# Weight parts copied two quarters ahead, unit 0 in round 8, 71 units, ScalarE's second-choice copy and a two-row bias

## Chip, core and metric

The kernel runs on one core of a Trainium2 chip. The metric is the device time of one execution in microseconds, as the median of several executions. Engines are PE (TensorE), DVE (VectorE), ACT (ScalarE), POOL (GpSimd) and SP (SyncE, which here only issues DMAs). Each engine runs its own list of instructions in order and waits on semaphores.

## What is computed

The input x is 32 sequences of 256 tokens with 128 features, 8192 tokens in all. The reference, cut to what matters:

```python
# block 1: a recurrence over the tokens of each sequence
h = layernorm(x) @ B_w.T                      # per token
state = tanh(exp(-min(A, 10)) * state + h_t)  # 256 steps in order
x = x + layernorm(states @ Wo.T + bo)
# block 2: mixture of experts, 2 of 8 for each token
xn = layernorm(x)
top_v, top_i = top_k(xn @ gate_w.T, 2); probs = softmax(top_v)
y_e = (silu(xn @ wg[e].T) * (xn @ wu[e].T)) @ wd[e].T   # I = 512
x = x + layernorm(sum over the two experts of prob * y_e)
```

## The kernel before

**Rounds.** The 256 steps of the recurrence are 16 groups (`NG`) of 16 steps. The kernel is written as 22 rounds (`NG + LAST`); in rounds 0 to 15 one group of steps runs, each step one DVE instruction (`drive`, L1226) and one Tanh on ACT (`hid`, L932), each waiting for the other. A round c also carries, for groups before it: the output product with `Wo` and the bias (L790, L793, group c-1), the sum into X (`add_x`, group c-2), the second layer norm (group c-3), its transposes and gate logits and the largest two (group c-4), and ranks, positions and the scatter (group c-5). A round is cut into four quarters of four steps; DVE's and ACT's other work stands between the steps, in an order written out by hand in the two `in_round` functions.

**Sorting by expert.** POOL scatters each token's normalised row twice, once per chosen expert, to `x_sorted` in DRAM (L554, 8 indirect DMAs per group). A row is taken from tile `xr`, whose second half is a copy of the first with another probability; `second_rows` (L1360) makes this copy on DVE after step 9. A unit is 256 sorted rows of one expert. There are MT = 2*8192/256 + 8 = 72 units in the code. Which rows and expert a unit has stands in a table that is filled in five parts as counts become final (`table_holds`, `table_rows`, `table_made`; `COUNTED`, `FIRST`); the first part, for units 0 to 3, is made in round 8. The engines read four experts at a time from it with a register load (`experts_of`, at L280).

**A unit.** SP loads its rows (L453) into one of six buffers. PE transposes them (L653), ACT and DVE split them into a high and a low part (L910, L1132). Each unit has two halves m = 2n and 2n+1; for a half ACT makes the high part of 512 weight columns (`part_high`, `w_hi`, L925), DVE the low part (`part_low`, `w_lo`, L1149), in WB = 3 buffers each. `part_high` for half m stands in the quarter of half m-1, as `part_low` does. PE multiplies gate and up (L664 to L666, 24 matmuls a unit), ACT takes Silu (`act_m`, L904), DVE multiplies (`hidT`, L1125), PE multiplies down for the unit before (L692, 16 matmuls a unit), DVE scales (`y_out`, L1156), SP stores to `y_sorted` (L461). Between them SP clears parts of `y_sorted` (`clear`, two per unit).

**Where units run.** `turn_of` gives rounds 9 to 21 two units each, 26 in all, a half per quarter (R0 = 9, UPR = 2). Units 26 to 71 run after the rounds (`alone`, FIRST_ALONE = 26).

**The end.** POOL gathers the two rows of each token, 8 indirect DMAs a group (L584, `gather`), waiting for the store of the last unit that holds rows of that group. `mix` adds them (L592), DVE and ACT take statistics (`SQUARES_AT`), POOL takes powers (`POWERS`, L599 and L615), DVE finishes (`FINISH_AT`, L1505, eight instructions for a pair of groups over two units), SP writes out (`OUT_AT`). The last group is mixed by DVE (L1554) after the last unit's `y_copy`.

The weights and the bias are prepared at the start and in rounds 2 to 7. The bias is added to the product with `Wo` by two matmuls of one row each, high and low part (L790).

## Time and profile before

| what | us |
|---|---|
| median of three executions (574.71 to 576.1) | 576.03 |
| the profiled execution's own time | 575.24 |
| its span, first to last instruction | 572.9 |
| PE busy | 488.6 (85%) |
| DVE busy | 447.3 (78%) |
| ACT busy | 340.9 (60%) |
| POOL busy | 336.4 (59%) |
| mean granted TensorE clock | 0.933 of full speed |

The first Tanh of the recurrence starts at 22.05 us. Rounds 8, 9 and 10 start at 112.99, 125.42 and 147.43 us (first Tanh of each), the recurrence ends at 251.5 us, units run alone from about 337 us, and the last `y_out` is written at 561.63 us. Busy time of an engine counts overlapping ends of its instructions twice, so neighbouring instructions start a little closer together than their durations say.

### The profile page before, as it was taken

The numbers are of one execution on the slowest core, as the hardware profiler recorded it, in microseconds if no ns is written. First come the engines' busy times: TensorE is split into PE (matmuls) and PEld (weight loads), VectorE is DVE, ScalarE is ACT, GpSimd is POOL, SyncE is SP. The second block draws the span as 40 slices with busy tenths as digits, with TensorE's granted clock in tenths as the row PEclk, the third lists the DMA queues.
The fourth block names the chain that finished last, engine by engine and source line by source line (L and its number), as shares of the span: only waits on it lengthen the run. The fifth ranks groups of instructions, "written<-read, shape, count | busy, mean of one in ns | idle before, by whom it ended". The sixth has DMA issues, their size and how long they took to land.

```text
span 572.9 us, 14314 instructions
## 1 busy us (share of the span) xinstructions
PE 488.6 (85%) x3795; PEld 452.1 (79%) x3795; DVE 447.3 (78%) x1728; ACT 340.9 (60%) x1043; POOL 336.4 (59%) x342
## 2 busy tenths in 40 slices
PE   1478686749989899889999989999999999899992
PEld 1256464538878798779999989999999999899991
DVE  4688567767889789888988887777777787988885
ACT  2699877656667666666654344555455666555541
POOL 4233227773555655467767105777887747757762
PEclk9868789767989999899999999999999999999996
DMA  9605447556736554276778733333333323244334
GB/s 197 142 1 172 161 130 222 188 202 241 248 127 221 208 200 160 101 256 237 272 259 286 221 104 94 106 105 93 103 99 102 100 62 103 82 143 139 116 102 133
DMA packets 65600, 89.32 MB, mean 156 GB/s; under 512 B 8937, under 2 KB 39922, under 8 KB 65522
## 3 DMA queue, kind: packets, MB, share of 16 engines
q1 hardware_dynamic: 57330, 71.55, 39.3%
q0 software_dynamic: 8192, 16.86, 10.0%
q8 instruction: 33, 0.54, 0.4%
q14 instruction: 45, 0.37, 0.2%
HBM read 28.52 MB, written 59.85 MB: 154 GB/s over the span
## 4 chain that ended last, share of the span: by engine, by line
PE 54%; DVE 21%; ACT 9%; issue 7%; POOL 2%; DVEq 1%; DMA 1%; ACTq 1%; POOLq 0%; SPq 0%
PE ps L692 16%; PE ps L664 10%; PE ps L665 9%; PE ps L666 9%; DVE w_lo L1149 4%; DVE drive L1226 3%; DVE hidT L1125 2%; PE ps L653 2%; ACT w_hi L925 2%; PE ps L793 2%; ACT act_m L904 2%; ACT hid L932 2%; DVE st L1314 1%; POOL x_sorted L554 1%; PE ps L790 1%
## 5 line engine op out<-in xcount | busy, mean ns | idle before, releaser
L664 PE MATMUL ps<-xeT_hi,w_hi 128*128 128x256 f32 x576 | 180.1, 313 | 24.4 <-ACT act_m L904 11.8
L665 PE MATMUL ps<-xeT_lo,w_hi 128*128 128x256 f32 x576 | 165.0, 286 | 0.0
L666 PE MATMUL ps<-xeT_hi,w_lo 128*128 128x256 f32 x576 | 164.9, 286 | 0.0
L554 POOL DMA_INDIRECT x_sorted<-xr,pos x128 | 129.3, 1010 | 56.8 <-issue 34.0
L692 PE MATMUL ps<-Wd,hidT 128*128 x1152 | 153.4, 277 | 0.2
L692 PEld LDWEIGHTS ps<-Wd,hidT 128*128 128x128 f32 x1152 | 141.7, 193 | 1.2 <-issue 0.7
L664 PEld LDWEIGHTS ps<-xeT_hi,w_hi 128*128 128x128 f32 x576 | 111.5, 194 | 29.2 <-issue 20.8
L904 ACT ACTIVATE act_m<-ps 128x512 f32<-128x512 f32 x144 | 85.6, 595 | 77.2 <-PE ps L666 77.2
L1125 DVE TENSOR_TENSOR hidT<-act_m,ps 128x512 f32<-128x512 f32 x144 | 98.5, 684 | 39.1 <-ACT act_m L904 31.1
L1149 DVE TENSOR_TENSOR w_lo<-W,w_hi 128x512 fp32r<-128x512 f32 x144 | 107.5, 746 | 24.3 <-ACT w_hi L925 21.3
L665 PEld LDWEIGHTS ps<-xeT_lo,w_hi 128*128 128x128 f32 x576 | 111.7, 194 | 0.0
L666 PEld LDWEIGHTS ps<-xeT_hi,w_lo 128*128 128x128 f32 x576 | 111.2, 193 | 0.0
L584 POOL DMA_INDIRECT H<-y_sorted,pos x64 | 64.2, 1003 | 52.3 <-issue 47.1
L932 ACT ACTIVATE hid<-drive 128x32 f32<-128x32 f32 x256 | 58.6, 229 | 57.4 <-DVE drive L1226 55.4
L925 ACT CAST w_hi<-W 128x512 fp32r x144 | 89.0, 618 | 5.2 <-PE ps L666 3.0
L1226 DVE SCALAR_TENSOR_TENSOR drive<-hid,decay 128x32 f32<-128x32 f32 x255 | 63.4, 249 | 22.1 <-ACT hid L932 19.8
L910 ACT CAST xeT_hi<-ps 128x256 fp32r<-128x256 f32 x72 | 26.5, 369 | 55.2 <-PE ps L653 54.8
L566 POOL TENSOR_TENSOR rs<-ve,half 128x8 f32<-128x8 f32 (+1 forms) x17 | 28.4, 1673 | 47.2 <-DVE ve L1326 34.7
L535 POOL TENSOR_TENSOR rs<-ve,half 128x4 f32<-128x4 f32 x16 | 16.1, 1008 | 34.9 <-DVE ve L1080 34.9
L584 POOL DMA_INDIRECT hid<-y_sorted,pos x32 | 30.5, 953 | 9.8 <-issue 9.8
L584 POOL DMA_INDIRECT tmp<-y_sorted,pos x32 | 30.5, 952 | 9.8 <-issue 9.8
L1132 DVE TENSOR_TENSOR xeT_lo<-ps,xeT_hi 128x256 fp32r<-128x256 f32 x72 | 30.2, 419 | 7.3 <-ACT xeT_hi L910 7.1
(163 smaller groups left out, 704.6 us busy)
## 6 DMA issues: line engine op xcount, KB each, us to landing
y_sorted<-zero SPq DMA_DIRECT2D x64, 512.0 KB, 4.5
stage_in<-x_sorted SPq DMA_DIRECT2D x72, 129.0 KB, 2.4
y_sorted<-y_out SPq DMA_DIRECT2D x72, 128.0 KB
X<-in_L_attn_x_dram SPq DMA_DIRECT2D x16, 256.0 KB, 7.3
out_dram<-H SPq DMA_DIRECT2D x32, 128.0 KB
stage_in<-in_L_ffn_wg_dram SPq DMA_DIRECT2D x8, 256.0 KB, 4.5
stage_in<-in_L_ffn_wu_dram SPq DMA_DIRECT2D x8, 256.0 KB, 3.3
stage_in<-in_L_ffn_wd_dram SPq DMA_DIRECT2D x8, 256.0 KB, 3.1
```

The source lines that it names most:

```text
L554: pool.indirect_dma_start(out=x_sorted, out_offset=bass.IndirectOffsetOnAxis(ap=pos[:, w, GT * g + k:GT * g + k + 1], axis=0), in_=xr[:, g ...
L584: pool.indirect_dma_start(out=to, out_offset=None, in_=y_sorted, in_offset=bass.IndirectOffsetOnAxis(ap=pos[:, w, GT * g + k:GT * g + k + ...
L664: pe.matmul(acc, hi, xeT_hi[:, m // 2 % 2, :], start=True, stop=False)
L665: pe.matmul(acc, hi, xeT_lo[:, m // 2 % 2, :], start=False, stop=False)
L666: last = pe.matmul(acc, lo, xeT_hi[:, m // 2 % 2, :], start=False, stop=True)
L692: last = pe.matmul(ps[:, y_bank(n), a * D:(a + 1) * D], hidT[:, at[0], at[1]:at[1] + P], Wd[:, bass.ds((listed[n] * IC + i) * D, D)], star ...
L904: act.activation(act_m[:, m % 2, :], ps[:, gate_bank(m), :], ACT.Silu).then_inc(silu_ok, 1)
L925: act.copy(w_hi[:, m % WB, :], part_of(m, listed[n])).then_inc(part_hi, 1)
L932: act.activation(hid[:, u, at_step(s):at_step(s) + NB], drive[:, s % 2, :], ACT.Tanh).then_inc(h_ok, 1)
L1125: dve.tensor_tensor(hidT[:, m % 4, :], act_m[:, m % 2, :], ps[:, up_bank(m), :], ALU.mult).then_inc(hid_ok, 1)
L1149: dve.tensor_tensor(w_lo[:, m % WB, :], part_of(m, listed[n]), w_hi[:, m % WB, :].bitcast(F32), ALU.subtract).then_inc(part_lo, 1)
L1226: dve.scalar_tensor_tensor(out=dst, in0=before, scalar=decay[:, 0:1], in1=hid[:, u, at_step(s):at_step(s) + NB], op0=ALU.mult, op1=ALU.add ...
```

## The change

- Two quarters: `part_high` for half m stands in the quarter of half m-2. `w_hi` gets four buffers (WH = 4), `w_lo` stays at three (WL = 3). The copy also waits for `part_lo`, since a buffer is read by DVE. `part_low` stays where it is.
- Unit 0 runs in the second half of round 8 (R0 = 8, `AHEAD_OF`), units 1 and 2 in round 9, and so on; FIRST_ALONE is 27. The first part of the table is made at the end of round 7, from step 12 on, instead of in round 8. `part_high(0)`, `part_high(1)` and `part_low(0)` stand after steps 4 and 5 of round 8.
- 71 units (MU = MT - 1) are run instead of 72. The 256 rows of `y_sorted` that unit 71 would write are written with zeros at the end.
- `second_rows` is moved from DVE, after step 9, to ACT, after step 5.
- The bias has its high and low part on two rows and is added by one matmul. Two more DVE instructions prepare it.
- `SQUARES_AT`, `FINISH_AT`, `OUT_AT` and `POWERS` are changed, a pair of groups is finished about one unit earlier; the seventh pair is finished within the loop of units. The statistics of group 14 come before the last `y_copy`.

```diff
-    XB, YB, WB, PACK = 6, 2, 3, 4
+    MU = MT - 1
+    XB, YB, WH, WL, PACK = 6, 2, 4, 3, 4
-    R0, UPR = 9, 2
+    R0, UPR = 8, 2
+    AHEAD_OF = UPR * R0 + 1
-    SQUARES_AT = (50, 52, 54, 56, 58, 62, 67)
-    FINISH_AT = (58, 60, 62, 64, 66, 69)
+    SQUARES_AT = (50, 52, 54, 56, 58, 62, 65)
+    FINISH_AT = (57, 59, 61, 63, 65, 67, 69)
-    OUT_AT = (64, 66, 68, 70, 74, 77)
+    OUT_AT = (63, 65, 67, 69, 71, 73, 76)
-    POWERS = {9: (0, 1), 10: (2, 3), 11: (4,), 13: (5,), NG - 1: (6,)}
+    POWERS = {9: (0, 1), 10: (2, 3), 11: (4,), 13: (5,), 14: (6,)}
         def turn_of(c, q):
-            return UPR * (c - R0) + q // 2 if c >= R0 else None
+            n = UPR * c + q // 2 - AHEAD_OF
+            return n if n >= 0 else None
# PE, in_round
+                if table_at(c - 1) == 0:
+                    table_rows(0)
                 turn(turn_of(c, 0), 0)
-                    for h in range(2):
-                        pe.matmul(tiles4(ps, 3 - u), ones_r[:], bo_parts[:, h:h + 1, :].broadcast_to([1, GT, D]),
-                                  start=h == 0, stop=False)
+                    pe.matmul(tiles4(ps, 3 - u), ones_r[:], bo_parts[:].broadcast_to([2, GT, D]), start=True, stop=False)
# ACT, part_high
-                    wait_for(act, u_mm, m - WB + 1)
-                    act.copy(w_hi[:, m % WB, :], part_of(m, listed[n])).then_inc(part_hi, 1)
+                    wait_for(act, u_mm, m - WH + 1)
+                    wait_for(act, part_lo, m - WH + 1)
+                    act.copy(w_hi[:, m % WH, :], part_of(m, listed[n])).then_inc(part_hi, 1)
# ACT, in_round
-                            part_high(2 * n + half + 1)
+                            part_high(2 * n + half + 2)
+                def second_rows():
+                    if valid(c - 4):
+                        g = c - 4
+                        act.wait_ge(l2_x, GT * (g + 1))
+                        act.copy(xr[:, g % 3, 1, :, 0:D], xr[:, g % 3, 0, :, 0:D]).then_inc(rows_ok, 1)
                 step(4)
+                if c == R0:
+                    part_high(0)
+                    part_high(1)
                 step(5)
+                second_rows()
# ACT, units alone
-                part_high(2 * n + 1)
+                part_high(2 * n + 2)
                 silu(2 * n)
-                part_high(2 * n + 2)
+                part_high(2 * n + 3)
# DVE, bias
+            dve.tensor_scalar(bo_low[:], bo_low[:], ident[0:2, 1:2], None, ALU.mult).then_inc(bo_ok, 1)
+            dve.wait_ge(bo_ok, 7)
+            dve.scalar_tensor_tensor(out=bo_parts[:, 0, :], in0=bo_high[:].bitcast(F32), scalar=ident[0:2, 0:1],
+                                     in1=bo_low[:], op0=ALU.mult, op1=ALU.add).then_inc(bo_ok, 1)
# DVE, in_round
                 step(5)
+                if c == R0:
+                    part_low(0)
-                second_rows()
                 step(12)
                 add_x(2)
+                if table_at(c) == 0:
+                    table_holds(0, STEPS_OF[0])
                 step(15)
+                if table_at(c) == 0:
+                    table_made(0)
```

## Rows read from the trace of the kernel before

**Rows 1.** Busy time of each engine by stage: start:end, length, then engines, clock, DMA.

```profile
113.00:125.42 12.42, 7.52 (x40) 5.45 (x38) 9.94 (x67) 7.21 (x31) 9.76 (x11) 0.65 0.40 136
125.42:147.43 22.01, 17.86 (x116) 16.09 (x117) 15.98 (x76) 13.76 (x45) 11.13 (x11) 0.73 0.79 282
147.43:251.50 104.07, 91.09 (x705) 82.79 (x704) 88.12 (x423) 67.11 (x245) 59.49 (x55) 0.95 0.51 177
251.50:337.00 85.50, 82.11 (x723) 78.14 (x721) 73.35 (x299) 45.45 (x105) 47.75 (x45) 1.00 0.72 245
...
337.00:545.00 208.00, 203.21 (x1732) 201.61 (x1733) 162.67 (x332) 115.72 (x290) 146.11 (x140) 1.00 0.36 103
```

**Rows 2.** Waits of DVE, ACT and PE, 147.4 to 251.5: us in total, times, longest.

```profile
DVE w_lo L1149 <- ACT w_hi L925: 10.3, 14, 1.6
...
ACT w_hi L925 <- PE ps L666: 3.0, 3, 1.1
...
PE ps L664 <- ACT act_m L904: 10.8, 10, 2.6
```

**Rows 3.** Timeline of ACT and DVE in round 11: start, duration, instruction, [idle before].

```profile
170.44 0.62 ACT L925 CAST w_hi<-W 128x512 fp32r x1
...
171.33 0.69 DVE L1149 TENSOR_TENSOR w_lo<-W,w_hi 128x512 fp32r<-128x512 f32 x1 [0.58 <-ACT w_hi L925]
```

**Rows 4.** Groups of instructions by line: busy us, mean ns, idle before.

```profile
L1365 DVE COPY xr<-xr 128x512 f32<-128x512 f32 x16 | 7.0, 438 | 0.0
L925 ACT CAST w_hi<-W 128x512 fp32r x144 | 89.0, 618 | 5.2 <-PE ps L666 3.0
```

**Rows 5.** The chain that ended last, in order of time: start, us, what.

```profile
15.90 0.29 DVE bo_row L1109
...
31.20 1.22 PE ps L790 x2
...
67.59 1.15 PE ps L790 x2
...
78.60 0.72 PE ps L790 x2
```

**Rows 6.** Timeline of DVE at step 7 of round 8.

```profile
118.69 0.16 DVE L1294 SCALAR_TENSOR_TENSOR nmr<-mv,rs 128x4 f32<-128x4 f32 x1 [0.76 <-POOL rs L566]
```

**Rows 7.** First load of a unit, its transposes, ACT's register load (min/median/max ns).

```profile
120.45 0.38 SPq L453 DMA_DIRECT2D stage_in<-x_sorted  x1
...
122.99 0.66 PE L653 MATMUL ps<-ident,stage_in 128*128 128x128 f32 x2 [0.48 <-issue]
...
L280 ACTq TENSOR_LOAD <-experts x1: 1081/1081/1081, 125.4 to 125.4; - x1
```

**Rows 8.** Timeline of DVE and POOL, units alone: two units' ends, a mix.

```profile
371.81 0.42 DVE L1156 TENSOR_TENSOR y_out<-ps,stage_in 128x256 f32<-128x256 f32 x1
376.68 0.42 DVE L1156 TENSOR_TENSOR y_out<-ps,stage_in 128x256 f32<-128x256 f32 x1
...
377.79 1.31 POOL L592 TENSOR_TENSOR H<-H,hid 128x512 f32<-128x512 f32 x1
...
377.93 1.73 DVE L1149 TENSOR_TENSOR w_lo<-W,w_hi 128x512 fp32r<-128x512 f32 x1 [0.21 <-ACT w_hi L925]
```

**Rows 9.** PE's waits for DVE, 337 to 545.

```profile
PE ps L664 <- DVE w_lo L1149: 4.7, 6, 1.7
```

**Rows 10.** Timeline of DVE and POOL at the end: unit 67, last gather, last mix.

```profile
544.57 0.39 DVE L1156 TENSOR_TENSOR y_out<-ps,stage_in 128x256 f32<-128x256 f32 x1
545.23 1.27 POOL L592 TENSOR_TENSOR H<-H,tmp 128x512 f32<-128x512 f32 x1 [1.70 <-DMA tmp<-y_sorted,pos]
548.74 0.96 POOL L584 DMA_INDIRECT H<-y_sorted,pos  x1 [2.23 <-DMA y_sorted<-y_out]
...
557.80 0.94 POOL L584 DMA_INDIRECT tmp<-y_sorted,pos  x1 [0.30 <-issue]
...
564.75 0.69 DVE L1554 TENSOR_TENSOR H<-H,tmp 128x512 f32<-128x512 f32 x1
```

More of the change, by code:

```diff
@@ L135, in build @@
         W = sb("W", [P, E * IC * 2 * P])
-        w_hi, w_lo = sb("w_hi", [P, WB, 512], F32R), sb("w_lo", [P, WB, 512], F32R)
+        w_hi, w_lo = sb("w_hi", [P, WH, 512], F32R), sb("w_lo", [P, WL, 512], F32R)
         Wd = sb("Wd", [P, E * IC * P])
@@ L292, in unit_exists @@
         def unit_exists(n):
-            return not isinstance(n, int) or 0 <= n < MT
+            return not isinstance(n, int) or 0 <= n < MU
         def in_rounds(eng, body):
@@ L472, in _ @@
             sp.wait_ge(w_t, NW)
-            for n in range(MT):
+            for n in range(MU):
                 if n >= XB:
@@ L484, in _ @@
                     store_out(OUT_AT.index(n))
-            for n in range(MT, MT + XB):
+            for n in range(MU, MU + XB):
                 store_rows(n - XB)
+                if n == MU + XB - 1:
+                    sp.dma_start(y_sorted[ROWS - UR:ROWS, :].rearrange("(p a) d -> p (a d)", a=2), zero[:, 0:2 * D]
+                                 ).then_inc(y_st[MU % YB], 16)
                 if n in OUT_AT:
@@ L662, in glu @@
                     cols = slice((2 * k + which) * P, (2 * k + which + 1) * P)
-                    hi, lo = w_hi[:, m % WB, cols], w_lo[:, m % WB, cols]
+                    hi, lo = w_hi[:, m % WH, cols], w_lo[:, m % WL, cols]
                     pe.matmul(acc, hi, xeT_hi[:, m // 2 % 2, :], start=True, stop=False)
@@ L832, in in_round @@
                               start=True, stop=True).then_inc(cn_mm, 1)
-                if table_at(c - 1) is not None and table_at(c - 1) < NF - 1:
+                if table_at(c - 1) is not None and 0 < table_at(c - 1) < NF - 1:
                     table_rows(table_at(c - 1))
@@ L866, in _ @@
             pe.wait_ge(x1_ok, GT * NG)
-            for n in range(FIRST_ALONE, MT + 1):
+            for n in range(FIRST_ALONE, MU + 1):
                 alone(n)
@@ L1054, in _ @@
                         squares(2 * SQUARES_AT.index(n - i) + i)
-            for g in range(2 * len(SQUARES_AT), NG):
-                squares(g)
+                if n == MU - 1:
+                    squares(NG - 2)
+            squares(NG - 1)
         @block.vector
@@ L1147, in part_low @@
                     dve.wait_ge(part_hi, m + 1)
-                    wait_for(dve, u_mm, m - WB + 1)
-                    dve.tensor_tensor(w_lo[:, m % WB, :], part_of(m, listed[n]), w_hi[:, m % WB, :].bitcast(F32),
+                    wait_for(dve, u_mm, m - WL + 1)
+                    dve.tensor_tensor(w_lo[:, m % WL, :], part_of(m, listed[n]), w_hi[:, m % WH, :].bitcast(F32),
                                       ALU.subtract).then_inc(part_lo, 1)
@@ L1403, in in_round @@
                 one_hot()
-                if table_at(c - 1) is not None and table_at(c - 1) < NF - 1:
+                if table_at(c - 1) is not None and 0 < table_at(c - 1) < NF - 1:
                     table_holds(table_at(c - 1), STEPS_OF[table_at(c - 1)])
@@ L1424, in in_round @@
                 step(8)
-                if table_at(c - 1) is not None and table_at(c - 1) < NF - 1:
+                if table_at(c - 1) is not None and 0 < table_at(c - 1) < NF - 1:
                     table_made(table_at(c - 1))
@@ L1506, in finish, with spread_one, finish_one @@
                                                  in1=X[:, j, :], op0=ALU.mult, op1=ALU.add).then_inc(f_ok, 1)
+            def spread_one(g):
+                dve.bn_stats(fst[:, g, :], H[:, GT * g, :]).then_inc(f_st, 1)
+                dve.wait_ge(f_st, g + 1)
+                dve.bn_aggr(fmv[:, g, :], fst[:, g, :]).then_inc(f_mv, 1)
+                dve.wait_ge(f_mv, g + 1)
+                dve.tensor_scalar(fv[:, GT * g:GT * g + 1], fmv[:, g, 1:2], EPS, None, ALU.add).then_inc(f_ve, 1)
+                dve.wait_ge(f_sq, (GT - 1) * (g + 1))
+                dve.tensor_scalar(fv[:, GT * g + 1:GT * (g + 1)], sq[:, GT * g + 1:GT * (g + 1)], 1.0 / D, EPS,
+                                  ALU.mult, ALU.add).then_inc(f_ve, 1)
+            def finish_one(g):
+                dve.wait_ge(f_rs, NG // 2 + g - NG + 2)
+                for j in range(GT * g, GT * (g + 1)):
+                    dve.scalar_tensor_tensor(out=H[:, j, :], in0=H[:, j, :], scalar=fr[:, j:j + 1], in1=X[:, j, :],
+                                             op0=ALU.mult, op1=ALU.add).then_inc(f_ok, 1)
             for n in range(FIRST_ALONE, TURNS):
```

61 lines of the change are left out of this document (20 added, 41 removed).

## The prediction

> **What bounds the kernel now.** I read the busy time by stage first, then who waits for whom in each stage, then the timeline of the stages that are not plain. The stages have different bounds. In rounds 10 to 15 (104 us for six rounds) no engine is full: PE is busy 91.1 us and DVE 88.1 us [rows 1]. The bound is the chain of steps, Tanh on ACT and `drive` on DVE, with the other work of both engines in between. DVE waits there 10.3 us in 14 pieces for `w_hi`, and PE 10.8 us for Silu, which is itself tied to a step [rows 2]. In rounds 16 to 21 and while the units run alone PE is the bound: 82.1 of 85.5 us and 203.2 of 208 us [rows 1], a unit alone takes 376.68 - 371.81 = 4.87 us [rows 8]. Round 8 is set by POOL: at step 7 DVE waits 0.76 us for POOL's power [rows 6], which stands behind POOL's eight scatters. Round 9 is 22.0 us long against 17.3 us for a round of the next six (104.07/6): there the first unit fills the pipeline. The last 28 us are a chain from unit 67's `y_out` over the gather of the last group to the last outputs [rows 10].
>
> **The change part by part.** All against the profiled execution's 575.24 us (span 572.9, 2.3 around it); the median, 576.03, is 0.8 above it, and I make no correction for that.
>
> *Bias.* Four pairs of bias matmuls stand on the chain that ended last: 1.22, 1.15, 0.72 [rows 5] and one more of 1.15 like the second. One of two matmuls goes: half of 4.24, 2.1 us off. Two DVE instructions come into the preparation, at 0.29 at most each by the nearest row of that kind [rows 5], and neighbours overlap: 0.4 on. Sum -1.7; bounds +0.4 (weights or POOL fill the hole) and -2.1.
>
> *Second rows on ACT.* DVE loses 0.44 us per round (neighbours overlap: 0.35 of it counts); ACT gets a copy from and to SBUF with 512 elements, which by ACT's `w_hi` costs 0.62 [rows 4]. It stands behind step 5, while DVE makes `w_lo` (0.69, [rows 3]) before it can run the next `drive`, so ACT's 0.62 is covered; if that cover is gone it is 0.62 a round on the chain. In rounds 4 to 8 I cost it at nothing, since POOL sets the pace.
>
> *Table in round 7, unit 0 in round 8.* The table's work only moves from round 8 to the end of round 7 (about 1.4 us on DVE), and POOL's power in round 8 comes no earlier or later for it; the 0.76 us of waiting takes the rest. Unit 0 is a new cost there. After step 4 ACT waits for the register load, 1.08 us [rows 7], then copies two parts (2 x 0.57 effective) and after step 5 the second rows; DVE has its own load in parallel and one `w_lo`. That is 2.9 us on the steps, less the slack at step 7: step 8 comes 1.7 us later, at 120.8. Its rows can't be there sooner: the scatter of group 2 is issued to 117.0 and lands at about 119, SP then needs 1 us to read the row and issue, and load to transposes took 122.99 - 120.45 = 2.5 us [rows 7]. So the transposes are at 122.6, both parts of the rows split at 124.1, and step 9 comes at 124.3, not at 120.3. The next three steps hold the first gate product, unit 1's rows and the first Silu; the same three in round 9 took 4.6 us. Then a quarter with a half unit, 4 to 4.3. Round 8 ends near 134.0 instead of 125.4. Round 9 now has no fill and the gain of the next paragraph: 17.3 less 1.3 = 16.0. It ends at 150.0 instead of 147.4: +2.6 us. Bounds: 0 (if the fill hides behind POOL) and +6 (if rows land later: SP's clears take 79% of the DMA engines in the first round with units [rows 1], and these clears too are moved to round 8).
>
> *Two quarters ahead, rounds 10 to 15.* DVE no longer waits for `w_hi`: in round 11 ACT's copy starts at 170.44 behind step 4, and `w_lo` stands 0.58 us idle until it is done [rows 3]. All of it is 10.3 us [rows 2]; the second rows give 6 x 0.35 = 2.1 more. Against it: ACT's and DVE's register loads now lie in different quarters, where before one hid the other; for each four units, three times here, that puts about 0.7 back: +2. Left is 10.4. What is late next: ACT's Tanh, which stands behind the same 0.6 us copy and ends when `w_lo` ends; and PE, which has 13 us of room in 104 and waits for Silu in 10.8 of it. The added wait for `part_lo` is for a part made two quarters before and costs nothing. The wait for PE's `up` (3.0 us in 3 pieces, [rows 2]) asks for the same half as before, since the fourth buffer and the second quarter cancel; Tanh is queued behind it. I take two thirds: -7. Bounds: -1.5 (Tanh takes the place of the wait) and -12.
>
> *Rounds 16 to 21.* PE has 3.4 us of room in 85.5 [rows 1]: -0.5; bounds 0 and -2.
>
> *One unit fewer alone, up to unit 67.* Unit 26 moves into round 21, where the number of units per round stays: -4.9 by the pitch of [rows 8].
>
> *Lead while alone.* PE waits 4.7 us in 6 pieces for `w_lo` [rows 9]. The row beside shows why: `w_lo` takes 1.73 instead of 0.69 us while POOL mixes, and had waited 0.21 for `w_hi` [rows 8]. Only the 0.21 goes, at some five places: -1.0; bounds 0 and -4.7. The Trainium skill ("GPSIMD Engine Reference", Specifications) says that POOL shares its SBUF interface with VectorE and contends with instructions that have two SBUF inputs. `w_lo` has two, wherever its high part was made, so the page speaks against a gain from the lead; without such a rule one could book all 4.7.
>
> *The end.* The last gather starts 4.2 us after unit 67's `y_out` (548.74 - 544.57), waiting for that unit's store, so later units hold no tokens in this data. Its last DMA is issued until 558.74 and lands 1.7 later, as the gather before did: 15.9 us after unit 67. But DVE adds the last group at 564.75, 20.2 after [rows 10], since unit 71's `y_out` (561.63) and the finish of a pair of groups stand before it. With 71 units the last `y_out` is some 12 us after unit 67, and that finish is done in the loop: DVE is free when the gather lands. Off: 20.2 - 15.9 = 4.3. From that add to the end, 8.2 us, nothing changes. But the loop now finishes six pairs before unit 67 instead of five, and units with such work took 5.6 instead of 4.9 us: +1.2. POOL's power for the seventh pair moves ahead of the last gather; POOL is free at 546.5, and 1.7 us fit before 548.74. Sum -3.1.
>
> Sum: -1.7 + 2.6 - 7.0 - 0.5 - 4.9 - 1.0 - 3.1 = -15.6; 575.2 - 15.6 = **559.6 us**.
>
> **The rivals.** (A) The wait only changes its name: Tanh behind ACT's copy, or PE's Silu wait, holds the rounds where they are, and rounds 10 to 15 give 1.5 instead of 7. For it: ACT's copy and DVE's `w_lo` are almost equally long (0.62 and 0.69), so little slack is left behind the wait. Against it: DVE stood idle with its work ready. 565.1 us. (B) All of it comes: rounds 10 to 15 give 12, the fill costs nothing: 559.6 - 5.0 - 2.6 = 552.0. For it: no engine is full there. (C) The fill doesn't do what it says: rows of unit 0 or 1 land late, the steps stand still, and round 8 costs +6 with the gain of rival A: 565.1 + 3.4 = 568.5. (D) Slower than before: the granted clock. It is 1.00 in the whole stage of units alone [rows 1], where PE's 203.2 us are the time. Were denser work in rounds 10 to 21 to lower the grant there, to 0.90 say, 203.2/0.90 adds 22.6: 582.2. It decides from a mean of about 0.92 down (+17.4). Against it: rounds 16 to 21 are already 96% PE at 1.00.
>
> The clock in round 9 is 0.73, in round 10 to 15 0.95 [rows 1]. I count no gain or loss from that.
>
> **How the numbers follow.** Forecast 0.53, A 0.22, B 0.15, C 0.05, D 0.04, and 0.01 for all gains lost. The range 551.0 to 568.5 takes in A, B and C. A measurement can tell about 0.3% (1.7 us) from no change. Faster by more than that: 0.53 + 0.22 + 0.15 + 0.05 = 0.95, of which I leave 0.01 to the middle; within: 0.02; slower: 0.04.
>
> **What would show it.** Right: in rounds 10 to 15 the line of DVE's `w_lo` waiting for `w_hi` is nearly gone and a round is near 16.1 us; round 10 starts near 150; unit 67's `y_out` is some 12 us earlier and the last add stands 16 us behind it; while alone a unit is still 4.87 us and PE still waits for `w_lo` during mixes. Wrong: DVE's `drive` waits for Tanh by as much as the old wait (A); a hole of more than 4 us at step 8 of round 8 (C); a clock below 1.00 after round 15 (D); the last add still behind the last `y_out`.

## The result: 5.0 us faster, not 15.6, and the profile after

| | before | changed |
|---|---|---|
| median of four runs, us | 575.37 (574.66 to 576.10) | 570.36 (569.75 to 571.25) |
| ratio, 95% interval | | 0.9925 [0.9899, 0.9952] |
| the profiled execution's own time | 575.24 | 569.75 |
| its span | 572.9 | 567.7 |
| mean granted clock | 0.933 | 0.948 |

The changed kernel is faster by 0.75%. The forecast of 559.6 us and the upper end of its range, 568.5, both lie below the measured 570.36. (The 0.75% is the ratio's; the two medians differ by 5.0 us, 0.87%.) The two spans differ by 5.2 us, and this is what has to be told apart.

The busy time by stage, read as [rows 1] (start:end, length, then PE, PEld, DVE, ACT and POOL busy, granted clock, share of the DMA engines, GB/s). The stages are round 8, round 9, rounds 10 to 15, rounds 16 to 21, and units alone up to unit 67:

```profile
113.20:134.40 21.20, 14.96 (x70) 12.39 (x69) 12.13 (x65) 12.33 (x41) 11.61 (x12) 0.60 0.72 257
134.40:150.10 15.70, 14.82 (x125) 13.49 (x124) 14.60 (x75) 12.20 (x43) 7.60 (x8) 1.00 0.36 123
150.10:248.00 97.90, 86.75 (x702) 78.40 (x701) 86.67 (x418) 70.71 (x251) 58.66 (x54) 1.00 0.57 192
248.00:338.50 90.50, 84.25 (x725) 80.92 (x724) 73.24 (x296) 47.44 (x108) 47.27 (x45) 0.96 0.71 240
338.50:543.60 205.10, 199.24 (x1695) 197.16 (x1694) 161.38 (x332) 113.94 (x286) 150.87 (x142) 1.00 0.37 103
```

Rounds 10 to 15 are 97.9 us here against 104.07 [rows 1], round 9 is 15.7 against 22.0, and round 8 is 21.2 against 12.4. The line that doesn't fit is the fourth. PE was busy 82.11 of 85.50 us there before; now it is busy 84.25 of 90.5, so PE stands idle for 6.2 us where there had been 3.4.

I set the two traces side by side at points that both have: the first Tanh of a round, and the `y_out` of the same step of the units (unit n after, unit n-1 before, where the units of a round are meant). This gives each step of the sum its measured value:

| step | forecast | measured |
|---|---|---|
| bias, to the start of round 8 | -1.7 | +0.2 (112.99 to 113.18) |
| rounds 8 and 9 | +2.6 | +2.4 (34.44 to 36.87) |
| rounds 10 to 15 | -7.0 | -6.5 (from the start of round 10 to the last Tanh: 103.9 to 97.4) |
| rounds 16 to 20 | -0.5 | -0.4 (`y_out` of unit 24 at 314.20, that of unit 23 before at 318.50: -4.3 in all, and the three lines above make -3.9 of it) |
| the units at 315 to 343 us | not in the sum | +4.9 (`y_out` of unit 28 at 342.95, that of unit 27 before at 342.33) |
| one unit fewer alone | -4.9 | -5.15 (`y_out` of unit 27 before at 342.33, of unit 28 at 347.48) |
| lead while alone, units 28 to 50 | -1.0 | +0.1 (109.5 to 109.7) |
| units 50 to 67 | +1.2 | +3.4 (87.6 to 91.0) |
| unit 67 to the last add | -4.3 | -4.2 (20.18 to 15.95) |
| last add to the end | 0 | 0 (8.12 both) |

Two lines carry most of the error: 4.9 us around 315 us, which no step of the forecast names, and 2.2 more than forecast in units 50 to 67.

**The hole at 315 us.** SP's own waits, 296 to 330 us (us in total, times, longest), of the changed kernel:

```profile
SPq L436 <- DMA x_sorted<-xr,pos: 9.0, 1, 9.0
```

and of the kernel before:

```profile
SPq L432 <- DMA x_sorted<-xr,pos: 2.8, 1, 2.8
```

The line is the wait at the head of `clear_tail`, which SP runs when it comes to unit 28 (`TAILS_AT = 28`): it zeroes the end of each expert's rows in `x_sorted`, and so must wait until the last group's scatters have landed. The timeline around it (start, duration, instruction, [idle before and releaser]), SP, DVE and PE of the changed kernel:

```profile
303.05 0.36 SPq L465 DMA_DIRECT2D y_sorted<-y_out  x1
304.48 0.37 SPq L457 DMA_DIRECT2D stage_in<-x_sorted  x1
315.03 1.45 SPq L438 DMA_DIRECT2D x_sorted<-zero  x2
319.04 0.36 SPq L465 DMA_DIRECT2D y_sorted<-y_out  x1
...
314.20 0.42 DVE L1178 TENSOR_TENSOR y_out<-ps,stage_in 128x256 f32<-128x256 f32 x1
...
324.91 0.42 DVE L1178 TENSOR_TENSOR y_out<-ps,stage_in 128x256 f32<-128x256 f32 x1 [5.41 <-DMA y_sorted<-y_out]
...
325.69 2.07 PE L698 MATMUL ps<-Wd,hidT 128*128 x8 [3.91 <-DVE y_out L1178]
```

SP issues a load at 304.48 and then nothing until 315.03. The store of unit 23, whose `y_out` was written at 307.59, stands in the same queue behind the wait; it is issued at 319.04, since the first tails and a clear stand before it too. There are two `y_out` buffers, so DVE waits 5.41 us for that store before it can write unit 25's, and PE, which needs the PSUM bank that DVE would empty, stands 3.91 us. In the kernel before the same wait was there, 2.8 us long, and no engine waited for a store.

The hole has a second part. The windows (columns as above) ahead of it, with it, and behind it:

```profile
310.00:318.00 8.00, 7.50 (x63) 7.06 (x63) 7.36 (x32) 3.76 (x8) 1.79 (x2) 1.00 0.24 79
318.00:325.50 7.50, 3.78 (x48) 3.38 (x46) 1.88 (x4) 2.00 (x4) 0.00 (x0) 0.95 0.99 324
325.50:329.00 3.50, 3.31 (x15) 3.31 (x16) 3.13 (x15) 0.00 (x0) 0.00 (x0) 0.50 0.42 128
329.00:333.00 4.00, 4.00 (x26) 4.00 (x25) 2.98 (x7) 1.46 (x4) 0.00 (x0) 0.68 0.34 102
```

PE works through 3.8 of 7.5 us, and then the granted clock is 0.50 for 3.5 us (1.2 GHz) and 0.68 for 4 more; the eight down matmuls at 325.69 take 2.07 us. Full speed would have saved at most 3.5 x 0.50 + 4.0 x 0.32 = 3.0 us of those 7.5, an estimate. So of the 4.9 us up to 3 are the lower clock that followed the hole. The DMA engines were at 0.99 in the hole (tails, clears and loads that SP had held back come at once), and DVE went on only 5.9 us after the store was issued; that this load delayed the store's landing is likely, and no run shows it.

What moved is plain: the units moved one earlier against the rounds, and the tails moved with them, but the last group's scatters did not.

**Rounds 10 to 15.** Waits of DVE and ACT, changed kernel, 150.1 to 248.0, to be held against [rows 2]:

```profile
DVE drive L1248 <- ACT hid L939: 3.2, 14, 0.9
...
DVE w_lo L1171 <- ACT w_hi L932: 1.4, 2, 1.0
...
ACT hid L939 <- DVE drive L1248: 23.3, 40, 1.4
ACT w_hi L932 <- PE ps L672: 1.8, 2, 1.3
ACT w_hi L932 <- DVE w_lo L1171: 1.2, 1, 1.2
```

DVE's 10.3 us for `w_hi` are now 1.4, and `drive`'s wait for Tanh is 3.2 us, so the wait has not changed its name. The added wait for `part_lo` shows once, 1.2 us, where the forecast had nothing. PE's wait for Silu:

```profile
PE ps L670 <- ACT act_m L910: 8.4, 13, 1.3
```

**Round 8.** Timeline of PE and ACT from its step 8 to the first Silu, changed kernel (before: [rows 6, 7]):

```profile
120.83 0.66 PE L659 MATMUL ps<-ident,stage_in 128*128 128x128 f32 x2 [2.56 <-DMA stage_in<-x_sorted]
...
121.52 0.37 ACT L916 CAST xeT_hi<-ps 128x256 fp32r<-128x256 f32 x1 [1.99 <-PE ps L659]
...
125.13 0.69 PE L659 MATMUL ps<-ident,stage_in 128*128 128x128 f32 x2 [0.93 <-DMA stage_in<-x_sorted]
...
126.38 0.23 ACT L939 ACTIVATE hid<-drive 128x32 f32<-128x32 f32 x1
126.63 1.28 ACT L910 ACT_TABLE_LOAD   x1
127.93 0.60 ACT L910 ACTIVATE act_m<-ps 128x512 f32<-128x512 f32 x1
```

PE waits for the rows of units 0 and 1 (2.56 and 0.93 us), and ACT stands 1.99 and 2.37 us until the transposes of each are done, with Tanh queued behind. Round 8 ended at 134.4; the forecast said 134.0, with round 10 at 150.0 (measured 150.1).

### The profile page after: what moved, and what is told of

Read it like the earlier page. It is cut to its first block and busy times, and to the rows that moved or that the text cites. A ratio compares the mean times of both kernels' runs of the same rounds, so it can differ in the third digit from the quotient of the medians.

```text
span 567.7 us, 14292 instructions
## 1 busy us (share of the span) xinstructions
PE 478.8 (84%) x3737; PEld 442.4 (78%) x3737; DVE 439.6 (77%) x1708; ACT 345.9 (61%) x1054; POOL 336.9 (59%) x342
## 3 DMA queue, kind: packets, MB, share of 16 engines
q0 software_dynamic: 8192, 16.86, 10.4%
## 5 line engine op out<-in xcount | busy, mean ns | idle before, releaser
L670 PE MATMUL ps<-xeT_hi,w_hi 128*128 128x256 f32 x568 | 176.6, 311 | 18.7 <-ACT act_m L910 9.0
L671 PE MATMUL ps<-xeT_lo,w_hi 128*128 128x256 f32 x568 | 161.8, 285 | 0.0
L672 PE MATMUL ps<-xeT_hi,w_lo 128*128 128x256 f32 x568 | 161.8, 285 | 0.0
L561 POOL DMA_INDIRECT x_sorted<-xr,pos x128 | 127.6, 997 | 56.9 <-issue 34.0
L1147 DVE TENSOR_TENSOR hidT<-act_m,ps 128x512 f32<-128x512 f32 x142 | 97.4, 686 | 42.5 <-ACT act_m L910 36.6
L670 PEld LDWEIGHTS ps<-xeT_hi,w_hi 128*128 128x128 f32 x568 | 109.1, 192 | 24.0 <-issue 18.5
L1171 DVE TENSOR_TENSOR w_lo<-W,w_hi 128x512 fp32r<-128x512 f32 x142 | 105.8, 745 | 9.5 <-issue 4.3
L671 PEld LDWEIGHTS ps<-xeT_lo,w_hi 128*128 128x128 f32 x568 | 109.4, 193 | 0.0
L672 PEld LDWEIGHTS ps<-xeT_hi,w_lo 128*128 128x128 f32 x568 | 108.8, 192 | 0.0
L591 POOL DMA_INDIRECT tmp<-y_sorted,pos x32 | 33.0, 1031 | 9.8 <-issue 9.8
L1178 DVE TENSOR_TENSOR y_out<-ps,stage_in 128x256 f32<-128x256 f32 x71 | 29.8, 420 | 11.6 <-DMA y_sorted<-y_out 7.3
```

The costliest lines, as they stand in the source:

```text
L561: pool.indirect_dma_start(out=x_sorted, out_offset=bass.IndirectOffsetOnAxis(ap=pos[:, w, GT * g + k:GT * g + k + 1], axis=0), in_=xr[:, g ...
L591: pool.indirect_dma_start(out=to, out_offset=None, in_=y_sorted, in_offset=bass.IndirectOffsetOnAxis(ap=pos[:, w, GT * g + k:GT * g + k + ...
L670: pe.matmul(acc, hi, xeT_hi[:, m // 2 % 2, :], start=True, stop=False)
L671: pe.matmul(acc, hi, xeT_lo[:, m // 2 % 2, :], start=False, stop=False)
L672: last = pe.matmul(acc, lo, xeT_hi[:, m // 2 % 2, :], start=False, stop=True)
L1147: dve.tensor_tensor(hidT[:, m % 4, :], act_m[:, m % 2, :], ps[:, up_bank(m), :], ALU.mult).then_inc(hid_ok, 1)
```

## The experiments

Each run is told with its median and its ratio to the kernel before, measured on the same chip. The runs lie on four chips, where the kernel before had medians of 575.79 (e1 to e4), 574.74 (e5 to e8), 575.42 (e9 to e12) and 576.93 us (e13 and e14), so a difference between two runs is given by the ratios too where that matters. Times of the kind "units 50 to 67" run from one `y_out` to the other and come from one profiled execution each. Every kernel here computes the whole output.

### Is the stall at the tails the missing 5 us?

Theory: SP's queue. Rival: units 24 to 28 were late for another reason, such as the lead's waits or a lower clock (0.96 in that stage). The edit to the changed kernel lets SP come to the tails two units later, and then do four at a time:

```diff
-    TAILS_AT = 28
+    TAILS_AT = 30
-                if TAILS_AT <= n < TAILS_AT + E // 2:
-                    clear_tail(2 * (n - TAILS_AT))
-                    clear_tail(2 * (n - TAILS_AT) + 1)
+                if TAILS_AT <= n < TAILS_AT + E // 4:
+                    for e in range(4):
+                        clear_tail(4 * (n - TAILS_AT) + e)
```

> The changed kernel with one difference: SP clears the eight tails of x_sorted at its units 30 and 31, four each, instead of at units 28 to 31, two each. The first tail waits for the scatters of the last group. Theory S (SP's queue): in the changed kernel SP stood from 304.8 to 315.0 us at that wait, the store of unit 23, ready at about 308, went out at 319.0, and unit 25's y_out came 5.4 us late. Then here unit 25's y_out follows unit 24's by 5 to 6 us instead of 10.7, no wait of DVE for a store of y_out over 1 us is left, units alone start about 5 us earlier, and the kernel takes 570.4 - 5 = 565.4 us. Rival T (the last table): the rows and experts of units 32 on, or POOL's scatters themselves, hold this stage, and SP's wait only shows it: then it stays at 570 within 1 us.

Measured 565.24 us, 0.9814 [0.9764, 0.9865]: 5.1 us off the changed kernel. In its waits of SP, 296 to 330 us, the line of the tails is gone, and what is left holds up no other engine:

```profile
SPq L442 <- DVE y_out L1178: 5.6, 4, 2.7
```

DVE's `y_out` comes without a wait at the place where it had 5.41:

```profile
314.95 0.42 DVE L1178 TENSOR_TENSOR y_out<-ps,stage_in 128x256 f32<-128x256 f32 x1
320.17 0.42 DVE L1178 TENSOR_TENSOR y_out<-ps,stage_in 128x256 f32<-128x256 f32 x1
```

The clock doesn't fall either. The window where it was 0.50, of e1_tails:

```profile
325.50:329.00 3.50, 2.32 (x19) 1.92 (x18) 3.22 (x8) 1.53 (x4) 0.00 (x0) 1.00 0.37 113
```

The control puts the same edit into the kernel before, where the wait was 2.8 us and hidden.

> Control: the kernel before with the tails cleared at SP's units 30 and 31. In its trace SP waited at the tails from 315.2 to 319.2 us, but no engine waited for a store of y_out. Theory: nothing, 575.4 within 1 us. Rival: the wait costs the kernel before too, and its removal gives 2 us or more.

Measured 577.16 us, 1.0023 [0.9996, 1.0051]: no gain, perhaps a little loss. So the 5 us are not a flaw of the tails that was always there. The one-unit shift made them. That is shown.

### What is the lead worth, and is it the lead?

One run takes the lead out of the changed kernel, the other puts it alone into the kernel before.

```diff
# e3_lead1, against the changed kernel
-    XB, YB, WH, WL, PACK = 6, 2, 4, 3, 4
+    XB, YB, WH, WL, PACK = 6, 2, 3, 3, 4
-                            part_high(2 * n + half + 2)
+                            part_high(2 * n + half + 1)
# the same in the units alone and at the start
```

> The changed kernel with part_high one quarter ahead and three buffers again, all else as changed. My theory: the lead alone gives most of what rounds 10 to 15 gained (104.1 to 97.4 us), some 5 of the 6.7 us, so these rounds take about 102 to 103 us here, DVE waits again about 10 us for w_hi there, and the kernel takes 575 us. Rival R: the gain in these rounds is from the second rows on ScalarE and the shorter bias, and DVE's wait for w_hi only turns into another: then 571 us or less, and the rounds take 98 to 99 us. While the units run alone I expect no difference over 1 us.

Measured 577.75 us, 1.0035 [1.0005, 1.0065]: 7.4 us more than the changed kernel (6.3 by the ratios). Rounds 10 to 15 take 102.4 us instead of 97.4, and the old wait is back (waits of DVE, 152.7 to 255):

```profile
DVE w_lo L1170 <- ACT w_hi L932: 9.4, 12, 1.8
DVE drive L1247 <- ACT hid L939: 2.0, 12, 0.2
```

> The kernel before with one part of the change alone: part_high two quarters ahead, four w_hi buffers. Unit 0 in round 9, 72 units, second rows on DVE, old bias, old end. Theory: rounds 10 to 15 fall from 104 to about 99 us (e3 lost 5 us there by the opposite edit, and 1 us in round 9) and nothing is taken back behind them, since units and scatters keep their distance: 575.8 - 6 = 569.8 us. Rival: with two loads of the expert table in different quarters and DVE still making the second rows, only half of it: 572.5.

Measured 569.34 us, 0.9883 [0.9835, 0.9931]: the lead alone in the kernel before gives 5.4 us against the median on its chip (6.7 by the ratio), and rounds 10 to 15 take 99.0 us instead of 103.9. It is a little better than the whole change (by 1.0 us, or 2.4 by the ratios, and the two intervals overlap). Both runs say that the lead is worth 5 us in these six rounds, and some 5 to 7 in all.

### Second rows on ACT

```diff
# e4_rows: ACT's second_rows() is taken out, DVE's is put back after step 9
-                second_rows()   # ACT, after step 5
+                second_rows()   # DVE, after step 9
```

> The changed kernel with the second rows copied by DVE after step 9 again. My theory: 0.35 us a round in rounds 10 to 15, 2.1 us in all, 572.5 us. Rival: DVE has room since it no longer waits for w_hi, so nothing: 570.4 within 0.5. Rival 2: ACT's 0.6 us copy behind step 5 had cost more on the steps than DVE's 0.44 did, and it is faster: 569.

Measured 571.36 us, 0.9914 [0.9883, 0.9946]: 1.0 us more than the changed kernel by the medians and 0.6 less by the ratios, so the whole time doesn't decide it. The rounds themselves say more: 10 to 15 take 99.1 us here, and 97.0 to 98.0 in the five kernels that have the lead, the copy on ACT and unit 0 in round 8 (97.4 in the changed kernel, so 1.7 us for six copies). The forecast had booked 2.1 gross for them. The lead (5.0) and this copy (1.7) together are 6.7, against the 6.5 that were measured.

### Is unit 0 in round 8 worth having?

The forecast priced it against the old kernel's round 9. Here it is put back, with the lead, the early table and the parts of the weights made in round 8 all kept, once with the later tails and once with nothing else:

```diff
# e8_round9, against e1_tails; e11_r9_only, against the changed kernel
-    R0, UPR = 8, 2
-    AHEAD_OF = UPR * R0 + 1
+    R0, UPR = 9, 2
+    AHEAD_OF = UPR * R0
-                if c == R0:          # ACT and DVE: first parts
+                if c == R0 - 1:
# PE's wait for the split rows holds from round R0 on as well (left out)
```

> The kernel e1_tails with unit 0 in round 9 again (26 units in the rounds, 45 alone), its first weight parts still made in round 8. Theory: an early unit costs the rounds 8 and 9 some 3 to 4 us (they take 36.2 us in e1_tails; here about 32.5) and saves one unit alone, 4.9 us, so it is worth 1 us only: 566.2 us. Rival: the fill is the same wherever it stands, so one unit in the rounds is worth the full 4.9: 570.

> The changed kernel with one part undone: unit 0 in round 9 (26 units in the rounds, 45 alone), its first weight parts still made in round 8; tails cleared at SP's units 28 to 31 as in the changed kernel. Theory: SP's stall in the changed kernel comes from the shift by one unit against the scatters; with the shift undone SP reaches unit 28 later, as in the kernel before, and the stall costs nothing. Then this runs like e8_round9, 561.5 us, and unit 0 in round 8 costs 570.4 - 561.5 = 9 us in all, 5 of them through SP's queue. Rival: SP's wait costs 5 us here as well: 566.5.

Measured 561.53 us, 0.9773 [0.9731, 0.9815], and 561.88 us, 0.9789 [0.9740, 0.9837]. I had expected the first to lose 1 us, and it gains 3.7 (2.4 by the ratios). By stage, the first against e1_tails: rounds 8 and 9 take 29.6 us instead of 36.2, rounds 10 to 15 take 95.7 instead of 98.0, and unit 67 comes 4.7 us earlier although one more unit runs after the rounds. The windows of rounds 8 and 9, first of e1_tails:

```profile
113.90:134.50 20.60, 13.37 (x71) 10.73 (x71) 12.11 (x65) 12.29 (x42) 11.61 (x12) 0.61 0.74 259
134.50:150.10 15.60, 14.62 (x124) 13.29 (x123) 14.50 (x74) 12.14 (x43) 7.61 (x7) 1.00 0.36 124
```

and of e8_round9:

```profile
114.10:125.80 11.70, 7.71 (x35) 5.52 (x34) 8.98 (x58) 8.60 (x35) 8.47 (x9) 0.50 0.49 164
125.80:143.70 17.90, 15.49 (x115) 14.02 (x116) 15.04 (x74) 13.24 (x45) 10.68 (x11) 0.88 0.83 296
```

With parts and table ready and the rows already sorted, the fill in round 9 costs little: 17.9 us against 22.0 before [rows 1]. In round 8 it costs 8.9 (20.6 less 11.7), because it stands behind the scatter of the group that unit 0 needs. So one unit earlier saves 4.9 at the end of the rounds and costs 6.6 in rounds 8 and 9, and 2.3 more in rounds 10 to 15. The last figure is no scatter: these six rounds take 97.0 to 98.0 us in the five kernels with the lead, the copy on ACT and unit 0 in round 8, and 94.5 to 95.8 in the five that differ by having it in round 9. SP's queue shows there as well. Its waits, 150 to 248 us, of the changed kernel:

```profile
SPq L449 <- DMA x_sorted<-xr,pos: 10.9, 1, 10.9
```

This is the wait for scatters at the head of a part of the table, again fixed to a unit's number; SP issues nothing from 160.97 to 177.23. Behind it DVE waits 1.23 us (at 184.55) for a store before it can write `y_out`, and PE 1.25 us for DVE. In e11_r9_only, told next, SP's longest wait of this kind from round 10 to 15 is 1.1 us, and no engine waits for a store. That accounts for some of the 2.3 us; the rest has no shown cause.

The second run closes the case of the stall from the other side. Its tails are still at unit 28, but units stand against rounds as before. SP's waits, 296 to 330 us:

```profile
SPq L436 <- DMA x_sorted<-xr,pos: 3.4, 1, 3.4
```

The wait is 3.4 us, as short as before, and the time is that of the run with later tails. In the changed kernel unit 0 in round 8 costs 8.5 us in all (570.36 less 561.88): 3.7 where the stall at the tails is out of the way (565.24 less 561.53), and the other 4.8 through that stall. By the ratios these are 7.8, 2.4 and 5.4.

### The end

The measured tail behind unit 67 came as forecast, but units 50 to 67 gave most of it back. Theory: the pairs of groups are finished too close together before unit 67. Rival: POOL is a second chain there, and whatever brings the units forward meets it.

```diff
# e2_late, against the changed kernel
-    FINISH_AT = (57, 59, 61, 63, 65, 67, 69)
+    FINISH_AT = (57, 59, 61, 63, 65, 69, 71)
-    OUT_AT = (63, 65, 67, 69, 71, 73, 76)
+    OUT_AT = (63, 65, 67, 69, 71, 75)
```

> The changed kernel with the finish of the sixth and seventh pair of groups on DVE at units 69 to 72 instead of 67 to 70, so that none of it stands before unit 67's y_out, and the seventh pair's output behind the loop of stores. Theory F (finish work before unit 67 was undersized): in the changed kernel unit 67's y_out came only 1.0 us earlier than before where unit 50's was 4.4 us earlier. Moving eight finish instructions behind unit 67 gives 1.2 to 2.2 us back: 568.2 to 569.2 us, with the last add of DVE still some 16 us behind unit 67. Rival G: POOL's mixes and powers during w_lo are what stretches units 60 to 67, whatever DVE finishes: 570.4 within 0.5.

Measured 569.21 us, 0.9898 [0.9865, 0.9930]: units 60 to 67 take 36.4 us instead of 38.4, and units 50 to 67 take 88.9 instead of 91.0. So 2.1 of the 3.4 us that this stretch had grown by were the sixth pair's finish, which stood before unit 67's `y_out`; the seventh's stands behind it in both. In the two kernels that follow, the same edit stands on the kernel with later tails, and on that with the first unit in round 9 as well:

> Both edits together on the changed kernel: tails cleared at SP's units 30 and 31, and the sixth and seventh pair finished after unit 67. They act in different stages, so if both causes are what I hold them for, the gains add: 570.4 - 5.1 - 1.2 = 564.0 us. If the later start of the gathers on POOL binds instead once units are early, e2's gain is lost here: 565.2.

> e8_round9 with the sixth and seventh pair finished after unit 67 as in e2_late. In e5_best unit 67 came 2.2 us earlier behind unit 60, but the last gather started 1.4 us later behind unit 67, since POOL's power for the seventh pair stood before it. In e8_round9 that power already ends 0.2 us before the gather starts. So theory: POOL is the second bound and nothing is won: 561.5 within 0.7. Rival: 1.2 us as in e2_late: 560.3.

Measured 565.33 us, 0.9811 [0.9763, 0.9860], and 562.11 us, 0.9784 [0.9744, 0.9825]. The gains don't add: 565.33 with the edit, 565.24 without it. In the first the units come earlier by 1.5 us (unit 67 at 537.53, not 538.98), and the tail is longer by 1.4 (17.46, not 16.06). Timeline of POOL in e5_best:

```profile
540.27 2.13 POOL L606 TENSOR_TENSOR fr<-fv,half 128x8 f32<-128x8 f32 x1
542.60 1.05 POOL L591 DMA_INDIRECT H<-y_sorted,pos  x1 [0.19 <-issue]
```

POOL's power for the seventh pair, 2.13 us, ends 0.2 us before the first DMA of the last gather. The gather starts 5.1 us behind unit 67. In the changed kernel it is 3.8:

```profile
543.60 0.41 DVE L1178 TENSOR_TENSOR y_out<-ps,stage_in 128x256 f32<-128x256 f32 x1
...
547.41 1.00 POOL L591 DMA_INDIRECT H<-y_sorted,pos  x1 [2.97 <-issue]
...
559.55 0.69 DVE L1573 TENSOR_TENSOR H<-H,tmp 128x512 f32<-128x512 f32 x1 [4.62 <-DMA tmp<-y_sorted,pos]
```

In the forecast this power "fits" before the gather. It does in the changed kernel and in e1_tails (ended at 540.08, gather at 542.78), and no longer in e5_best, where unit 67 comes 1.4 us sooner than in e1_tails and the power 1.9 us later. It doesn't in e8_round9, e10_r9_late and e11_r9_only either: there too the power ends 0.2 us before the gather, and the tail is 17.1 to 17.3 us. In e2_late the margin is used up too (0.2 us), but there the gather still starts 4.0 us behind unit 67.

What the finish before unit 67 costs depends on what POOL does beside it. Timelines of DVE and POOL before unit 67's `y_out`, first of the changed kernel, then of e11_r9_only (DVE):

```profile
541.42 2.26 DVE L1524 SCALAR_TENSOR_TENSOR H<-H,fr,X 128x128 f32<-128x128 f32 x4
...
541.46 1.28 POOL L599 TENSOR_TENSOR H<-H,tmp 128x512 f32<-128x512 f32 x1 [1.70 <-DMA tmp<-y_sorted,pos]
```

```profile
533.22 1.13 DVE L1524 SCALAR_TENSOR_TENSOR H<-H,fr,X 128x128 f32<-128x128 f32 x4
```

The same four instructions take 2.26 us beside POOL's add and 1.13 with no add beside them. From unit 66 to unit 67 it is 6.05 us in the changed kernel, 4.92 in e11_r9_only and 4.54 in the kernel before.

The next two kernels have the first unit in round 9 and change the end: the finishes one unit later with two of them behind unit 67, and the old end as it was (the seventh pair finished and its power taken after the loop):

```diff
# e13_finish58 and e14_oldend, against e11_r9_only
-    FINISH_AT = (57, 59, 61, 63, 65, 67, 69)
+    FINISH_AT = (58, 60, 62, 64, 66, 69, 71)   # e13_finish58
+    FINISH_AT = (58, 60, 62, 64, 66, 69)       # e14_oldend, SQUARES_AT and POWERS as before too
```

> e11_r9_only (561.9 us) with every pair finished one unit later, as in the kernel before, and the sixth and seventh after unit 67 (FINISH_AT 58, 60, 62, 64, 66, 69, 71). From unit 50 to unit 67 the changed kernel takes 91.0 us where the kernel before takes 87.6. Theory D (DVE's finish instructions before unit 67 are this 3.4): this stretch falls back to 88 us here; but POOL's power for the seventh pair still stands before the last gather, so only about half reaches the end: 560.5 us. Rival P (POOL): the stretch is long because of POOL's mixes and powers, and stays above 89.5: 561.9.

> e11_r9_only with the whole order of the end as in the kernel before (SQUARES_AT, FINISH_AT, POWERS; the seventh pair finished after the loop), but still 71 units and group 14's statistics before the last y_out. Units 50 to 67 should take 87.6 us. Behind unit 67 the last gather is followed by the seventh pair's power and its finish: the last add comes about 18.4 us after unit 67, where it was 20.2 before and 17.3 in e11. Theory D: -3.4 + 1.1 to 2.4, so 559.6 to 560.9 us, i.e. the new order at the end was worth less than nothing and only the missing unit is. Rival: the new order is right as it is: 562 or more.

Measured 562.73 us, 0.9785 [0.9743, 0.9828], and 562.93 us, 0.9790 [0.9745, 0.9834]. Units 50 to 67 take 90.1 us in both, against 90.4 in e11_r9_only and 87.6 in the kernel before; in e10_r9_late they take 90.3. So with the first unit in round 9 the place of the finishes is worth 0.3 us at most, and the theory holds only for the changed kernel, where e2_late won 2.1. In e14_oldend DVE has one long wait for POOL, in its timeline:

```profile
549.25 2.19 DVE L1525 SCALAR_TENSOR_TENSOR H<-H,fr,X 128x128 f32<-128x128 f32 x8 [3.49 <-POOL fr L606]
```

It stands behind unit 67 (534.0), so it is part of the tail (17.35 us) and has no share in units 50 to 67. The last run takes everything out but the 71 units, the new end and the early table and first parts:

```diff
# e12_end_only, against e11_r9_only: one quarter of lead with three buffers,
# second rows on DVE, the bias by two matmuls
-    XB, YB, WH, WL, PACK = 6, 2, 4, 3, 4
+    XB, YB, WH, WL, PACK = 6, 2, 3, 3, 4
```

> The change without unit 0 in round 8, without the two quarters (three buffers, one quarter), with the second rows on DVE and the old bias: what is left is 71 units, the new order at the end, and the first table and first weight parts made in rounds 7 and 8. Theory: the end gives 4.3 us behind unit 67 and loses 1.2 to 2.2 before it, the earlier parts save 1 to 2 us of the fill in round 9: 575.4 - 4 = 571.4 us. Rival: the tail's gain belongs to units being early and is not there alone: 574 or more.

Measured 575.92 us, 1.0023 [0.9994, 1.0052]. Unit 67 to the last add is 15.7 us instead of 20.2, and units 50 to 67 take 92.4 instead of 87.6. The end's gain of 4.4 us is paid back by 4.8 before it. The lead alone, with the old end, showed the same: 91.7 us for units 50 to 67. One or the other is enough to lose 4 us, and both together lose 3.4. What they share is that mixes, powers and finishes of the pairs meet the units at another phase. Two things are seen: the finish beside POOL's add, 1.1 us in the changed kernel, and PE's wait for `w_lo` in this stretch, 3.4 us before, 4.5 in the changed kernel, 5.0 in e11_r9_only, 5.8 in e6_leadonly and 6.1 in e12_end_only. How the rest is split, and why a phase is good or bad, stays open.

### The bias

```diff
# e7_bias, against e1_tails: the old preparation and
+                    for h in range(2):
+                        pe.matmul(tiles4(ps, 3 - u), ones_r[:], bo_parts[:, h:h + 1, :].broadcast_to([1, GT, D]),
+                                  start=h == 0, stop=False)
```

> The kernel e1_tails with the bias added by two matmuls of one row each again, and its preparation as before. Forecast of the prediction: the one matmul is worth 1.7 us. What the traces say so far: round 5 began 0.3 to 1.1 us earlier in the changed kernels, round 8 not earlier. So theory now: POOL's scatters and the weight loads fill the hole, 565.2 + 0.5 = 565.7 us. Rival: the forecast's 566.9.

Measured 566.29 us, 0.9842 [0.9791, 0.9893], beside 565.24 for e1_tails. The 1.05 us (1.6 by the ratios) are of the right sign and inside both intervals. The traces don't bear it out: round 8 started at 113.2 to 116.0 us in the eleven kernels with the new bias (mean 114.4) and at 111.8 to 114.1 in the five with the old one (mean 113.0), and the first Tanh at 22.65 to 23.02 against 21.81 to 22.41, behind the two added instructions.

## Why the forecast was wrong, step by step

**What bounds the kernel** was read rightly: rounds 10 to 15 shrank when DVE's wait for `w_hi` went, and rounds 16 on followed PE.

**Bias, -1.7.** Not shown: 1.05 us in one comparison, within its scatter, +0.2 in the two profiles, and over all profiles round 8 starts no earlier with the new bias. It was a small term in a stretch that varies by more than it from run to run, and the forecast should have said so.

**Second rows.** Right. ACT's copy took 0.60 us (117.48 in round 8), forecast 0.62, and putting it back cost 1.7 us over six rounds (one profile against five).

**Rounds 8 and 9, +2.6.** The arithmetic held: round 8 ended at 134.4 (134.0), round 10 began at 150.1 (150.0), so the rows that arrive late, the register load and the two steps at a standstill were priced well in sum. What failed is the comparison behind it. The step was held against the old round 9, with its 22.0 us, and I never asked what round 9 would cost in the new kernel without unit 0 in round 8. That is 17.9 us, and with it the move is a loss of 1.7 us before anything else happens (6.6 less 4.9). This was no error of the sum, which compares with the old kernel, but of the choice.

**Lead in rounds 10 to 15, -7.** Right in size (-6.5) and in kind: 10.3 us of waiting became 1.4, Tanh's wait grew by 0.8 only (2.4 to 3.2), and the sum of the stretch is close to the two thirds taken. Part of that agreement is luck. With the first unit in round 9 the same changes take these rounds from 104.0 us (e12_end_only) to 95.3 (e11_r9_only), 8.7 us, and unit 0 in round 8 gives some 2 back, for which the forecast had no term. Rival A is refuted by e3_lead1 and e6_leadonly. One wrong sentence: the wait for `part_lo` did cost, 1.2 us, once.

**Rounds 16 to 21, -0.5.** This is the step that failed; up to unit 24 it held (-0.4), behind it it didn't. The text priced it by PE's room alone, 3.4 us, between 0 and -2. But SP's queue has a wait there that is fixed to a unit's number (the tails at unit 28) and is released by a round's event (the last group's scatters). The change moves units against rounds by one, 4.9 us; the wait went from 2.8 to 9.0, past what two `y_out` buffers could bear here, and +4.9 us came of it, the fall of the granted clock behind the hole included. For round 8 I had counted SP's clears; at the other end of the rounds I had not walked through its queue. No rival of mine held it, and none of the bounds.

**One unit fewer, -4.9.** Right (-5.15).

**Lead while alone, -1.0.** In the two profiles nothing came: units 28 to 50 take 109.7 us against 109.5. But the same code as before took 110.3 there in e9_tails_before, and kernels that differ by the lead say 0.6 to 0.8: 110.26 in e3_lead1 against 109.67, 110.28 in e12_end_only against 109.48 in e11_r9_only. So the size was near, and the table's +0.1 is in part a low sample of the kernel before. PE's waits, 338.5 to 543.6, against [rows 9]:

```profile
PE ps L670 <- DVE w_lo L1171: 5.9, 8, 1.7
```

5.9 us in 8 pieces instead of 4.7 in 6. The forecast's sentence that the 4.7 would stay held. The wait for the high part had been next to nothing; `w_lo` itself is long: in the units alone the ten that run beside one of POOL's adds take 1.41 us in the median, up to 2.34, and the other seventy 0.68. The Trainium skill ("GPSIMD Engine Reference", Specifications) says that POOL contends with VectorE's instructions that read two operands from SBUF. This trace agrees, with 1.41 against 0.68 us.

**The end, -3.1.** The tail was right: -4.2, forecast -4.3. The 1.2 us for a sixth finish before unit 67 were too small by 2.2: the stretch grew by 3.4. The forecast took the price of one more finish and left everything else in place. In the changed kernel the finish of the sixth pair cost 2.1 and not 1.2 (e2_late), and 1.1 of it are four instructions that ran beside POOL's add. The other 1.3 were not in the sum and have no shown cause; the lead alone or the new end alone each costs 4 to 5 us in this stretch (e6_leadonly, e12_end_only). And the sentence that POOL's power fits before the last gather holds by a margin that the next improvement uses up (e5_best, e11_r9_only).

**Rivals B, C, D.** B is refuted: DVE's wait went almost whole, but rounds 10 to 15 gave 6.5 us and not 12, and the fill cost 2.4. C is refuted: the rows were late by what was forecast. D: denser work lowered no clock, 1.00 from round 9 to 15 and while units ran alone. The clock did fall after round 15, as D's sign says, and cost up to 3 us, but behind a hole.

In sum: +4.9 from SP's queue, +2.2 from units 50 to 67, +1.9 in the stretch up to round 8 (where the bias was booked) and +1.1 from the lead while alone make 10.1 of the 10.4 us by which the span's gain (5.2) fell short of the 15.6.

The best version is the changed kernel with its first unit in round 9: 561.5 us with the later tails, 561.9 without. It is 8.5 us faster than the changed kernel (7.8 by the ratio) and 2.1 to 2.3% faster than the one before.

## What to carry to other kernels

When a change shifts one index against another (units against rounds), go through every in-order queue and list the waits that are tied to the one and released by the other, DMA queues first. Here a hidden wait of 2.8 us became one of 9.0 us, and it held up stores that had nothing to do with it. Price a moved piece against the best kernel without that move, not against the old one: the first unit one round earlier looked like a gain of 2.3 us net, and was a loss of 2.4 to 3.7 by itself and of 7.8 to 8.5 with the stall that it brought. And take with care the gain of a tail that is downstream of a second engine's chain, since the stretch before it can take the gain back.

## What was not expected of the hardware

- A hole of 3.9 us on PE in a stage that was otherwise dense (7.5 us with 3.8 busy) was followed by 3.5 us at a granted clock of 0.50 and 4 us at 0.68. By the estimate above that put up to 3 us on top of the hole. In e1_tails and e11_r9_only, which lack the hole, the clock was 1.00 in the same windows.
- The granted clock of round 9 rose from 0.73 to 1.00, and that of rounds 10 to 15 from 0.95 to 1.00 (2.4 GHz being full speed). The rise was worth nothing that could be seen: rounds 10 to 15 took 103.9 us in the kernel before at 0.95 and 104.0 in e12_end_only at 1.00. A deeper fall went with longer rounds, in one profile: in e9_tails_before, with the code of the kernel before up to there, the mean clock of these rounds was 0.91 and they took 107.9 us. From 171 to 175 us it was 0.50, with PE busy all the 4 us, and that round took 19.8 us instead of 17.3.
- ACT's load of the Silu table took 1.28 us in the middle of a step of the recurrence, and the Silu followed at once (126.63 + 1.28 = 127.91, start at 127.93).
- The same code up to the start of round 8 differs by up to 2.8 us between kernels (113.2 to 116.0), more than the small terms of a sum such as this one.
